# Routing weights of a routed attention moved from a stage of their own into the attention's loop

### Which function is being tuned?

```python
def _gating(hidden_states, sim_matrix, gates):
    flat = hidden_states.reshape(b * t, c)
    logits = _l2norm(flat, -1) @ _l2norm(sim_matrix, 0) - jax.nn.sigmoid(gates)
    gated = jax.nn.relu(logits)
    mask = (gated > 0).astype(gated.dtype)
    inactive = jnp.sum(mask, axis=1) == 0
    _, top_idx = jax.lax.top_k(logits, 2)
    fb = jnp.sum(jax.nn.one_hot(top_idx, E, dtype=mask.dtype), axis=1)
    mask = mask + inactive[:, None].astype(mask.dtype) * fb
    return jax.nn.softmax(jnp.where(mask > 0, gated, -jnp.inf), axis=-1)

h = _layernorm(x)                                   # _l2norm divides by sqrt(sum(x*x) + 1e-12)
rw = _gating(h, sim_matrix, gates)
q = jnp.einsum('btc,ech,bte->bth', h, q_proj, rw)   # k and v in the same way
scores = jnp.einsum('bqh,bkh->bqk', q, k) / math.sqrt(128)
attn = softmax(where(causal, scores, -inf))
ao = jnp.einsum('bqk,bkh->bqh', attn, v)
x = x + jnp.einsum('bth,ehc,bte->btc', ao, o_proj, rw)
```

### What does the change do?

The router stage is gone. The attention stage loads the similarity matrix, the gates, the ranks and the causal mask with its weights, during the delta rule. Every engine now follows a list made by `switch_steps()`, written out for all 16 tiles with no hardware loop. A tile is normalised (n), turned (X) and multiplied by the similarity matrix (L) six tiles ahead. The routing weights come in five batches (2, 4, 4, 4 and 2 tiles) of 26 VectorE steps (r) each; the first batch stands ahead of the first projection, the others are put in two steps behind each of M0 to M12. The projections of tile 0 have the n, X and L of tiles 2 to 5 between them. The roots and reciprocals of the norms are powers on GpSimd, and the sigmoid of the gates is built from an exponential. The copy step between the two searches for a peak is dropped.

```diff
--- before.py
+++ after.py
@@ -1006,173 +1006,63 @@
...
-SWITCH_LOADS = 4
+SWITCH_LOADS = 8
 def load_switch(sp, res, a):
+    sp.dma_start(res.sim[:], a["L0_ffn_sim_matrix"].rearrange("(k p) e -> p k e", p=P)).then_inc(res.switch_loaded, 16)
+    sp.dma_start(res.gates[:], a["L0_ffn_gates"].to_broadcast([P, EXPERTS])).then_inc(res.switch_loaded, 16)
+    sp.dma_start(res.rank[:], a["rank16"].to_broadcast([P, EXPERTS])).then_inc(res.switch_loaded, 16)
+    sp.dma_start(res.causal[:], a["causal"]).then_inc(res.switch_loaded, 16)
...
-def switch_router(nc, res, a):
...
 SWITCH_ORDER = ["M0", "n", "M1", "a", "M2", "M3", "b", "M4", "M5", "p", "M6", "M7", "c", "M8", "d", "M9", "o0", "M10",
-                "o1", "M11", "o2", "M12", "o3", "X", "M13", "o4", "M14", "o5", "M15", "o6", "o7"]
+                "o1", "M11", "o2", "M12", "o3", "X", "M13", "o4", "M14", "o5", "L", "M15", "o6", "o7"]
 M_BANKS, O_BANKS = 4, 2
 O_PER = 2
+PAIRS_OUT = EXPERTS // O_PER
+ROUTE_AHEAD = 6
+ROUTED = [(0, 2), (2, 6), (6, 10), (10, 14), (14, 16)]
+ROUTE_STEPS = 26
+def switch_steps():
+    for u in range(2):
+        yield from ((u, "n", 0), (u, "X", 0), (u, "L", 0))
+    for s in range(ROUTE_STEPS):
+        yield 0, "r", s
+    for e in range(EXPERTS):
+        yield 0, "M", e
+        if e < 4 * 3 and e % 3 == 0:
+            yield from ((2 + e // 3, "n", 0), (2 + e // 3, "X", 0))
+        elif e < 4 * 3 and e % 3 == 1:
+            yield 2 + e // 3, "L", 0
+    for t in range(TILES):
+        batch = [b for b, (first, last) in enumerate(ROUTED) if first == t + 2]
+        for what in SWITCH_ORDER:
+            if what[0] == "M":
+                if t + 1 < TILES:
+                    yield t + 1, "M", int(what[1:])
+                for b in batch:
+                    for s in (2 * int(what[1:]), 2 * int(what[1:]) + 1):
+                        if s < ROUTE_STEPS:
+                            yield b, "r", s
+            elif what in "nXL":
+                if t + ROUTE_AHEAD < TILES:
+                    yield t + ROUTE_AHEAD, what, 0
+            else:
+                yield t, what[0], int(what[1:] or 0)
 def switch_attention(nc, res, a, prefetch):
@@ -1180,85 +1070,109 @@
...
+            @block.gpsimd
+            def _(pool):
+                def settled(ins, sem, count):
+                    ins.then_inc(sem, 1)
+                    pool.wait_ge(sem, count)
+                settled(nc.gpsimd.memset(minus_half[:], -0.5), s_half, 1)
+                pool.wait_ge(res.switch_loaded, 16 * SWITCH_LOADS)
+                nc.gpsimd.tensor_tensor(sim_sq[:], sim[:], sim[:], ALU.mult).then_inc(s_simsq, 1)
+                pool.wait_ge(s_var, 1)
+                nc.gpsimd.tensor_tensor(res.rstd[:, :, 0], var_eps[:], minus_half[:], ALU.pow).then_inc(s_rstd, 1)
+                pool.wait_ge(s_rstd, 1)
+                settled(nc.gpsimd.tensor_tensor(row_norm[:], res.rstd[:, :, 0], res.rstd[:, :, 0], ALU.mult),
+                        s_row_norm, 1)
+                settled(nc.gpsimd.tensor_tensor(row_norm[:], row_norm[:], res.mean_var[:, :, 1], ALU.mult),
+                        s_row_norm, 2)
+                settled(nc.gpsimd.tensor_scalar(row_norm[:], row_norm[:], float(DIM), TINY, ALU.mult, ALU.add),
+                        s_row_norm, 3)
+                pool.wait_ge(s_simsum, 1)
+                settled(nc.gpsimd.tensor_tensor(sim_norm[:], sim_norm[:], minus_half[:, 0:EXPERTS], ALU.pow), s_sim, 1)
+                for k in range(KC):
+                    nc.gpsimd.tensor_tensor(sim[:, k, :], sim[:, k, :], sim_norm[:], ALU.mult).then_inc(s_sim, 1)
+                nc.gpsimd.tensor_tensor(row_norm[:], row_norm[:], minus_half[:], ALU.pow).then_inc(s_row_norm, 1)
...
-                def turned(u, p):
+                def turned(u):
                     pe.wait_ge(s_xn, u + 1)
+                    after(pe, s_dots, u)
+                    if u >= ROUTE_AHEAD:
+                        pe.wait_ge(s_headT, u - ROUTE_AHEAD + 1)
                     for k in range(KC):
                         mm = nc.tensor.transpose(b_ps[:, ROWS_AT + k * P:ROWS_AT + (k + 1) * P],
-                                                 xn[:, k * P:(k + 1) * P], res.ident[:])
+                                                 xn[u % 2][:, k * P:(k + 1) * P], res.ident[:])
                     mm.then_inc(s_turn, 1)
+                def logit(u):
+                    pe.wait_ge(s_xnT, u + 1)
+                    pe.wait_ge(s_sim, KC + 1)
+                    for k in range(KC):
+                        mm = nc.tensor.matmul(b_ps[:, 0:EXPERTS], xnT[:, u, k, :], sim[:, k, :],
+                                              start=k == 0, stop=k == KC - 1)
+                    mm.then_inc(s_logit, 1)
...
+                pe.wait_ge(res.switch_loaded, 16 * SWITCH_LOADS)
+                pe.wait_ge(s_simsq, 1)
+                for k in range(KC):
+                    mm = nc.tensor.matmul(m_ps[0][:, 0:EXPERTS], res.ones[:], sim_sq[:, k, :],
+                                          start=k == 0, stop=k == KC - 1)
+                mm.then_inc(s_simps, 1)
+                for t, what, n in switch_steps():
+                    if what == "X":
+                        turned(t)
+                    elif what == "L":
+                        logit(t)
+                    elif what == "M":
+                        project(t, n)
+                    elif what == "a":
...
                     elif what == "c":
                         pe.wait_ge(s_probs, t + 1)
+                        pe.wait_ge(s_dots, min(t + ROUTE_AHEAD, TILES))
...
             @block.scalar
             def _(act):
+                act.wait_ge(res.switch_loaded, 16 * SWITCH_LOADS)
+                nc.scalar.activation(gates[:], gates[:], ACT.Exp, scale=-1.0).then_inc(s_gates, 1)
+                for t, what, n in switch_steps():
+                    if what == "X":
+                        act.wait_ge(s_turn, t + 1)
+                        nc.scalar.activation(xnT[:, t, :, :].rearrange("p k q -> p (k q)"),
+                                             b_ps[:, ROWS_AT:ROWS_AT + DIM], ACT.Copy).then_inc(s_xnT, 1)
+                    elif what == "L":
+                        act.wait_ge(s_logit, t + 1)
+                        nc.scalar.activation(dots[:, t, :], b_ps[:, 0:EXPERTS], ACT.Copy).then_inc(s_dots, 1)
+                    elif what == "r" and n == ROUTE_STEPS - 4:
+                        width = ROUTED[t][1] - ROUTED[t][0]
+                        act.wait_ge(s_shift, t + 1)
+                        nc.scalar.activation(score[:, 0:width, :], score[:, 0:width, :], ACT.Exp).then_inc(s_odds, 1)
...
+                routing = Chain(dve, s_route)
+                def dve_step(ins):
+                    routing.step(ins)
+                    routing.settle()
+                def routes(b):
+                    first, last = ROUTED[b]
+                    shape = [P, last - first, EXPERTS]
+                    w_logits, w_active, w_one, w_two, w_score = (m[:, 0:last - first, :] for m in (logits, active, one,
+                                                                                                  two, score))
+                    w_peak, w_best, w_inactive = (m[:, 0:last - first] for m in (peak, best, inactive))
+                    wide = lambda m: m.unsqueeze(2).to_broadcast(shape)
+                    dve.wait_ge(s_dots, last)
+                    dve.wait_ge(s_row_norm, 4)
+                    dve_step(nc.vector.tensor_tensor(w_logits, dots[:, first:last, :], wide(row_norm[:, first:last]),
+                                                     ALU.mult))
+                    yield
+                    dve_step(nc.vector.tensor_tensor(w_logits, w_logits, gates[:].unsqueeze(1).to_broadcast(shape),
+                                                     ALU.subtract))
+                    yield
+                    source, ranks = w_logits, rank[:].unsqueeze(1).to_broadcast(shape)
+                    for chosen in (w_one, w_two):
+                        dve_step(nc.vector.tensor_reduce(w_peak, source, AX.X, ALU.max))
+                        yield
+                        dve_step(nc.vector.tensor_tensor(w_score, source, wide(w_peak), ALU.is_equal))
+                        yield
+                        dve_step(nc.vector.tensor_tensor(w_score, w_score, ranks, ALU.mult))
+                        yield
+                        dve_step(nc.vector.tensor_reduce(w_best, w_score, AX.X, ALU.max))
+                        yield
+                        dve_step(nc.vector.tensor_tensor(chosen, ranks, wide(w_best), ALU.is_equal))
+                        yield
+                        if chosen is w_one:
+                            dve_step(nc.vector.scalar_tensor_tensor(w_two, w_one, -BELOW_ALL, w_logits, ALU.mult,
+                                                                    ALU.add))
+                            yield
+                            source = w_two
...
```

(130 more changed lines are left out.)

70 lines of the change are left out of this document (31 added, 39 removed).

### Where does the old version spend its time?

How to read it: one execution, slowest core, us unless ns; L and a number is a source line. 1 busy time by engine, 2 the same in 40 slices (tenths; PEclk the granted TensorE clock), 3 DMA queues, 4 the chain that set the end, 5 groups by cost and what they waited for, 6 DMA issues and landing times. The chain is left out here.

```text
span 1957.1 us, 44492 instructions
## 1 busy us (share of the span) xinstructions
PE 1716.8 (88%) x17430; PEld 1281.7 (65%) x17430; DVE 1020.2 (52%) x2765; ACT 576.5 (29%) x1344; POOL 288.6 (15%) x335
## 2 busy tenths in 40 slices
PE   4999999589997659999999997999998540999997
PEld 2767676489996535555555543777776440999997
DVE  3666666356673445666666664666666630111111
ACT  2545555234442111000000002555554320111111
POOL 1010100146553000000000001101010005122212
PEclk9999999689998769999999998999999755999999
DMA  3101010600000010000000001110132043666662
GB/s 107 34 23 34 24 39 21 172 3 3 3 3 8 1 30 1 0 0 0 0 0 0 0 0 33 34 32 26 34 109 88 21 137 117 203 179 184 184 173 73
DMA packets 63074, 104.45 MB, mean 53 GB/s; under 512 B 7728, under 2 KB 40624, under 8 KB 62896
## 3 DMA queue, kind: packets, MB, share of 16 engines
q1 hardware_dynamic: 55744, 93.48, 15.2%
q0 software_dynamic: 7152, 8.43, 2.6%
HBM read 86.22 MB, written 16.59 MB: 53 GB/s over the span
## 5 line engine op out<-in xcount | busy, mean ns | idle before, releaser
L1252 PE MATMUL switch_m_ps<-switch_held_wqkv,switch_xnT 128*128 128x384 f32 x1024 | 358.8, 489 | 1.0 <-ACT switch_xnT L1292 1.0
L1252 PEld LDWEIGHTS switch_m_ps<-switch_held_wqkv,switch_xnT 128*128 128x128 f32 x1024 | 189.8, 191 | 139.8 <-issue 45.1
L1331 DVE SCALAR_TENSOR_TENSOR switch_qkv<-switch_m_ps,held_route,switch_qkv 128x384 f32<-128x384 f32 x240 | 148.1, 617 | 115.5 <-PE switch_m_ps L1252 114.8
L1793 PEld LDWEIGHTS moe_h_ps<-moe_xsT,moe_w 128*128 128x128 f32 x1248 | 146.5, 193 | 1.9
L385 PE MATMUL x_turn_ps<-res_ident,x_probs 128*128 128x128 f32 x1024 | 143.7, 276 | 4.1 <-DVE x_probsT L523 2.4
L1793 PE MATMUL moe_h_ps<-moe_xsT,moe_w 128*128 128x128 f32 x1248 | 146.6, 276 | 0.0
L1357 DVE SCALAR_TENSOR_TENSOR res_x<-switch_o_ps,held_route,res_x 128x256 f32 (+1 forms) x256 | 123.8, 484 | 34.8 <-PE switch_o_ps L1279 19.7
L1803 PE MATMUL moe_y_ps<-moe_held_w,moe_hiddenT 128*128 x624 | 141.0, 379 | 0.0
L385 PEld LDWEIGHTS x_turn_ps<-res_ident,x_probs 128*128 128x128 f32 x1024 | 118.7, 141 | 32.0 <-issue 19.5
L357 PE MATMUL x_stage_ps<-x_ctxT,x_weights_wk 128*128 128x512 f32 x256 | 130.5, 634 | 7.7 <-ACT x_queries L433 3.0
L1279 PE MATMUL switch_o_ps<-switch_held_wo,switch_headT 128*128 128x512 f32 x256 | 130.2, 602 | 0.6 <-ACT switch_headT L1312 0.4
(11 more groups left out here) (273 smaller groups left out, 2601.3 us busy)
## 6 DMA issues: line engine op xcount, KB each, us to landing
moe_w<-in_L_ffn_w SPq DMA_DIRECT2D x39, 1024.0 KB, 4.9
x_ctxT<-in_ctx_T SPq DMA_DIRECT2D x32, 512.0 KB, 3.9
moe_held_w<-in_L_ffn_w SPq DMA_DIRECT2D x1, 8192.0 KB, 29.0
rows<-gate_zeros SPq DMA_DIRECT2D x1, 5031.0 KB, 20.0
moe_xs<-rows SPq DMA_DIRECT2D x39, 129.0 KB, 2.1
res_x<-in_x SPq DMA_DIRECT2D x2, 1024.0 KB, 6.9
switch_held_wo<-in_L_ffn_o_proj SPq DMA_DIRECT2D x1, 2048.0 KB, 17.7
out<-res_x SPq DMA_DIRECT2D x1, 2048.0 KB, 24.8
```

The costliest lines, as they stand in the source:

```text
L1252: mm = nc.tensor.matmul(m_ps[e % M_BANKS][:, 0:3 * FFN_HEAD], xnT[p][:, k, :], wqkv[:, e, k, :], start=k == 0, stop=k == KC - 1)
L1331: ins = nc.vector.scalar_tensor_tensor(qkv[p][:, :], product, weight, qkv[p][:, :], ALU.mult, ALU.add)
L1793: mm = nc.tensor.matmul(h_ps[n][:, f * P:(f + 1) * P], w1[j % EXPERT_WEIGHTS][:, k, at:at + P], xsT[j % 2][:, k, :], start=k == 0, stop=k ...
```

### How long did it take before?

| what | before |
|---|---|
| median of 3 runs | 1960.45 us (1959.63 to 1964.77) |
| the profiled execution's own time | 1959.35 us |
| its span | 1957.1 us |
| TensorE matmul busy | 1716.8 us, 88% |
| TensorE weight load busy | 1281.7 us, 65% |
| VectorE busy | 1020.2 us, 52% |
| ScalarE busy | 576.5 us, 29% |
| GpSimd busy | 288.6 us, 15% |
| mean granted clock of TensorE | 0.93 of full speed |

### Did it help?

Change in run time: -1.5%.

The changed kernel takes 1932.04 us (median of 4 runs, 1930.92 to 1932.96) against 1961.70 us (4 runs, 1959.63 to 1964.77) on the same chips: a ratio of 0.9847, with a 95% interval of 0.9830 to 0.9864. That is 29.7 us less. The profiled execution took 1932.41 us, its span is 1930.6 us (before 1957.1 us).

The account below looks back on a forecast made before the run. The prediction took TensorE to bound the attention's loop and no engine to bound the stretch ahead. Its terms, -38 + 5 + 10 + 5, came to about -18 to -20 us: 1941 us expected, between 1930 and 1950.

Parts of the forecast that it names:

- The stretch ahead of the loop: From the router stage's first operation to the first projection: a string of waits of 54.3 us, to be shortened but not removed.
- an earlier stream of projections: Ahead of the loop: with the first batch's routing weights there after some 18 us, projections start about 36 us earlier.
- a wait that goes: Ahead of the loop: the turn at 736.92 us with its 1.03 us wait goes, for another 2 us.
- waits between tile 0's projections: Four turns between tile 0's projections each wait for VectorE, by 1.03 us and the transposes, giving back 4 to 5 us.
- The powers on GpSimd: In the new stage's start: three powers one after the other, estimated at 2 to 3 us each at 16 wide.
- The logits in the loop: Four matmuls per tile move onto TensorE's full loop: 0.7 us with the switch, 10 us for 14 tiles.
- a switch that isn't there: In each tile's logits on TensorE: a switch raises about 0.5 us at full clock to 0.7 us.
- The stalls by the routing steps: In the loop: late softmax steps on VectorE stall TensorE 1 to 2 us in each of four turns, 4 to 6 us.
- The rival that ended slower: VectorE falls behind in every routed turn and written-out code starves queues: 3 us per turn, about 1968 us; slower had chance 0.03.
- a string of waits: The router stage, from 658.88 us to the first projection at 713.14 us: 54.3 us in which no engine is the bound.

### Why the prediction held, and which of its terms were too large

**The main cause.** The kernel became 29.7 us faster (1961.70 to 1932.04 us) because the string of waits ahead of the attention's loop got shorter: from the stage's first statistics to the first tile's score product (its q times k, the same point of the loop in both kernels) it takes 52.9 us and took 84.5 us, 31.6 us less. Before, all 16 tiles were turned and multiplied at 3.51 us per pair, then came routing steps on all of them and a second set of statistics, and the first projection started 54.3 us after the first statistics. Now only two tiles stand ahead, and the first routing weights are there after 18.7 us. The loop behind it, bound by TensorE, gave back only 3.6 us in 15 turns, and its tail 0.3 us. The prediction was 1941 us, between 1930 and 1950, with 0.92 on faster; the time lies in the range, near its lower end, and the forecast gain of about 19 us was a third too small.

**The stretch ahead of the loop** was forecast at 36 us for an earlier stream of projections and 2 us for a wait that goes, less 4 to 5 us for waits between tile 0's projections: about 33 us, or 30 us with the logits of four tiles, which lie there too, at the forecast's 0.7 us each. It is 31.6 us. The first routing weights were expected 18 us into the stage and come after 18.7 us. The powers on GpSimd, estimated at 2 to 3 us each, take 2.90 us. TensorE did get only one projection done before them, then sat idle 4.52 us, and waited 1.03 us at each of the next three turns. The forecast left the clock out. These windows show it at the start of tile 0's projections, in the kernel before and then after the change; the granted clock is the third figure from the end:

```profile
713.00:740.00 27.00, 25.26 (x73) 14.51 (x74) 10.56 (x18) 1.75 (x3) 0.00 (x0) 0.93 0.11 29
```

```profile
661.00:680.00 19.00, 7.15 (x20) 4.46 (x20) 7.76 (x48) 2.55 (x7) 9.85 (x9) 0.50 0.26 72
680.00:690.00 10.00, 8.56 (x27) 5.41 (x27) 2.53 (x6) 0.95 (x3) 0.00 (x0) 0.77 0.00 1
```

With levels of 0.50 and 1.00 these means are 3.8 us at the lower level before, and 4.6 us after the change besides the one projection of 2.91 us that came earlier. Half of the difference, about 2 us, is an estimate of what the change loses by it; it is part of the 52.9 us.

**The logits in the loop** were forecast at 0.7 us per tile, 10 us for 14 tiles. The step that failed is the size: a turn with logits takes 28.95 us, and with the logits left out 28.51 us, so they cost 0.44 us. The ten that lie in the loop cost 4.4 us, and 0.9 us comes back, which the forecast had at nothing, because the turns of four tiles moved out of the loop (28.51 less 28.29 us each). The estimate scaled a duration at half the clock to about 0.5 us, close to the measured 0.44 us, and then added 0.2 us for a switch that isn't there. The busy time of the weight loads is 16.50 us in a turn with logits and 16.05 us in one without, so it grows by as much as the turn. By the Trainium skill, "TensorE: Matmul & The Clock Gate", section "LDWEIGHTS (loading the stationary operand)", a load of 128 columns takes 128/1.2 = 107 ns, which gives an estimate of 0.43 us for the four loads of a tile. This case's trace agrees at the full clock, with its 0.44 us. At a granted clock of 0.50 it does not: where all tiles are routed ahead and a tile takes 1.17 us, 76 loads take 14.50 us, 0.19 us each, and there the measurement decides.

**The stalls by the routing steps** were forecast at 4 to 6 us, and there are none. Turns with a batch in them take 28.95 us like their neighbours, and taking out all steps together with the logits gave back nothing beyond the logits' 0.44 us per turn. The step that failed is that VectorE would run late into TensorE's waits. A window with 24 of the 26 steps has VectorE busy for 23.66 us of 29.00 us, 4.4 us more than in a turn without steps (19.25 us of 28.95 us), where the forecast had put some 6 us for all 26. The steps filled time in which it waited for projections. That the four projection banks took up what unevenness was left is likely, but no run shows it.

**The sum.** In the loop the forecast had 7 us for ten tiles' logits and 5 us for stalls, 12 us in all, and 3.6 us were measured. That is 8.4 of the 10.7 us by which the gain was forecast too small; the rest, about 2 us, lies in the stretch ahead of the loop and in the spread of the runs. The mechanism, a shorter string of waits ahead of a loop that pays little, held. The time came out in the range although both costs in the loop were too high, because the range was wide enough for it.

**The rival that ended slower**, with VectorE behind in each routed turn and written-out code that starves the queues, did not happen in either half. The kernel before with nothing but its loop written out has a ratio of 1.0001 (0.9991 to 1.0011). Its price of 1968 us doesn't follow from its own terms either: 3 us in each of the four routed turns, with the forecast's other terms, gives about 1949 us, and 1968 us would take ten such turns.

**Where the 31.6 us come from** was left as "a string of waits", and the runs took it apart further than the forecast did, against the theory that was then held:

- With all routing ahead of the first projection, tile by tile at 2.53 us, the kernel took 1954.62 us, which looked like proof that the overlap with the projections makes the gain.
- With all routing ahead once more, but each turn put ahead of the logits of the tile before and both in banks of their own, a tile took 1.17 us and the kernel 1935.31 us. The stage was 24.2 us shorter than before, with no routing in the loop, against 27.7 us in the change.
- So most of the gain is to be had by merging the two stages (one set of statistics, one turn per tile, no router barrier) with a well-packed row of tiles. The change gets it in another way, by doing only two tiles ahead. How much of it is the merging alone, at the router's old pace of 1.75 us per tile, was not run: the pace would be 16 tiles x 0.58 us = 9 us of the 24.2 us, by this arithmetic.

**The powers on GpSimd** are a part of the change that costs. With square roots on ScalarE and reciprocals on VectorE instead, the norms' products on VectorE and the gates' exponential behind the first turned tile, the stage took 494.6 us instead of 498.2 us (median 1930.13 us against 1932.04 us). By the Trainium skill, "ScalarE: Activation LUTs", section "What ACT_TABLE_LOAD costs", a switch of table sets is a load of 1283 ns and a drain of 1380 ns. The trace agrees on the load (1.28 us), and shows no drain around it: the copy before it ends at 665.28 us, the load starts at 665.29 us, and the exponential follows it at 666.59 us. There the measurement decides. The load ran beside TensorE's first logits and cost about 0.3 us: TensorE's next turn waited 0.66 us for the copy of the logits, where it waits 0.36 us in the change.

### What carries over to other kernels?

Small work of a stage that waits step by step is worth moving under an engine-bound loop when the other engines have idle time in each turn: 104 steps of VectorE went in for nothing, and only what landed on the bound engine was paid, 0.44 us for the four small matmuls of a tile. Before the gain is put down to the overlap, pack the row that stays ahead as well as it goes; here that and the merging of the two stages brought 24.2 of 27.7 us with no routing in the loop. A power on GpSimd has to be off the first operation's path, or a root and a reciprocal elsewhere are cheaper.

### What did the runs show of the hardware that was not expected?

- A power of GpSimd takes 1.64 us for 8 elements per partition (in the delta rule of the kernel before) and 2.90 us for 16: 0.16 us for each further element, by these two sizes, while a product of 128x16 takes 0.22 us there.
- A hardware loop of seven passes and its written-out copy have turns of the same 28.51 us.
- How a row of small dependent matmuls is ordered, and which of them share a bank and so wait for a copy, sets its pace more than twofold at the same clock. The windows of the two kernels that route all tiles ahead show it, the one whose next turn waits for the copy of the logits in the shared bank (2.53 us per tile) and then the one with the next turn put first and in banks of its own (1.17 us). Order and banks were changed together, so their shares are open:

```profile
671.40:700.00 28.60, 19.29 (x68) 13.62 (x68) 4.57 (x12) 6.30 (x23) 0.00 (x0) 0.50 0.00 1
```

```profile
671.50:686.00 14.50, 14.50 (x75) 14.50 (x76) 4.54 (x11) 7.00 (x25) 0.71 (x1) 0.50 0.01 2
```

The granted clock is 0.50 (1.2 GHz) in both. TensorE is busy for 19.29 of 28.60 us in the first and for all of the second.
